# Attention scores of token tiles 2 and 3 as 32-row matmuls in row groups, two heads in two banks, in a one-core hybrid block kernel

## The chip, the cores and the metric

The kernel runs on one core of one Trainium2 chip. The metric is the device time of one execution in microseconds (us): the median of three runs.

## The reference

`x` is 8 sequences (batch entries) of 512 tokens and 256 channels, all in float32. Four residual parts follow each other: latent attention, a feed-forward part with blockwise FP4 rounding, a two-directional state-space part (Mamba), and the same feed-forward part again. The change touches the attention alone:

```
qkv = x @ c_attn_w.T + c_attn_b                 # 16 heads of 16 channels
q_lat, k_lat, v_lat = (each head) @ w.T + b      # 32 latents a head
q_lat, k_lat = rotated by position
q_for_k = q_lat @ wqk_w.T + wqk_b
att = einsum('bhql,bhkl->bhqk', q_for_k, k_lat) * 32**-0.5
att = softmax(where(causal, att, -inf))
y_lat = einsum('bhqk,bhkl->bhql', att, v_lat)
```

The contraction of the scores (`att`) is over only 32 latents.

## The kernel before, in words

**Two streams.** The state-space scans of one batch entry run as 64 units `K`. In each unit ScalarE writes two factor tiles (`factors`, L1342), GpSimd the products (`make_dBu`, L1057), VectorE runs two scans and two multiplications (L920, L927), and TensorE adds the states up with an identity matmul (`state_sum`, L1632 to L1647, recorded at L1644). Beside these units every engine advances a "side" stream, a generator of visits: the merge and second feed-forward part of the entry before, then latents, attention, first feed-forward part and preparation of the entry after. The tables `VISITS` (L152) give for each engine, and for the first, the middle six and the last entry, how many visits are made before and after each unit's own work: 128 digits in base 36. Each engine has its own queue and works in order. The attention of entry 0 runs ahead of all units, in a "front" without scans.

**Attention.** `attention_steps` (L90) lays the work out in steps. Token tiles `t` (128 queries each) see `(t+1)*128` keys. A step `S` makes scores in one PSUM bank: 4 heads for t=0, 2 for t=1, and one head for t=2 (384 keys) and t=3 (512 keys), so tiles 2 and 3 take 16 steps each of the 44. `T` and `P` steps normalize and project a finished tile; they come only before an even head. The banks rotate: step `i` uses bank `SB[i % 3]`.

At visit `i` each engine does a fixed part of several steps in flight. TensorE (L1518 to L1582): turns the probabilities of step `i-3` (L1528, recorded at L1380; waits for the exponentials of `i-3`), multiplies two finished heads with the values (L1543, in 32-column groups, when step `i-5` is an odd head), and then makes the scores of step `i`, after waiting until the exponentials of the last user of its bank, as a rule step `i-3`, are done. VectorE takes the negated maximum of step `i-1` (L785), ScalarE the exponentials of step `i-2` (L1187) and copies the turned probabilities of `i-4` (L1111).

**The scores.** The four heads of one `m` lie on the 128 partitions, 32 latents each. So that one head can be multiplied by a 128-row matmul, GpSimd spreads the queries of each tile into `qz`, with zeros in the rows of the other heads (`spread_heads`, L990 to L995, two instructions for each tile). The matmul reads all 128 rows of the keys `lat[1]`. A last bf16 matmul (L1570) adds the causal mask to the 128 columns of the diagonal and signals the step. `HEADS` (L87) puts neighbouring heads, even and odd, into different row groups of one `m`.

Of the kernel before, what the change touches and what calls it, by code (L numbers as in the profile page):

```python
# [15 lines left out]
ACT = mybir.ActivationFunctionType  # L16
# [5 lines left out]
P = 128  # L22
B, T, C = 8, 512, 256
TT = T // P
# [118 lines left out]
def mixed_with(i):  # L143
# [10 lines left out]
        "PE": "a010410104211100110301201100102004010400012020100460010623403100"  # L154
              "02202010130117106023bf014033001004730205300000011000000002001000",
        "DVE": "1000156031510121010120120001011010151001200121011112013305022312"
               "500211010133010706080c550332017300050702101010000201000002001000",
        "ACT": "g000010031230100000103110120100000430012101201120030142052041020"
               "6201101202120440068120d60071530410280103110020000000000000020010",
        "POOL": "0001d01020802011000110001030000202412010000111202024410411500005"  # L160
                "0130201007104311072830g41140271002000011010100000220202031030010",
        "SP": "zn030m100100001000010102000100000000001100003043020f901000020008"
              "0c00000000000101000001000000000000801281121010000000020000000100",
    },
    "middle": {
        "PE": "3200110000050000511100p01630130217021011221110117103011420202300"
              "30030331112120201003081815000050y3080045106100100020100001000000",
        "DVE": "300002001000006001060b086523220004402310011321012020151313121121"
               "3112210221121211111121043114071c098b1153129600011001000010000000",
        "ACT": "1030010000000000703080a66345041311210111600001010120008253011213"  # L170
               "1210311212012212002211231570027050o72107180123000001010000001100",
        "POOL": "5000010103201011157952200180340101007010202401101332170100110170"
                "3000003000520400009000600790010680ig01200001001010c0000200001011",
        "SP": "5002000d63030010200300000003020300041040290070101000000080bc0030"
              "7100000090000110011001000004ze7750000070091610000000001000000020",
    },
    "last": {
        "PE": "3004000000102010212003010058102002052020100052100312010000000000"
              "0000000000000000000000100000000000000000001000000000000000000000",
        "DVE": "1101000004010200300204031114410320121201010111334210010000000000"  # L180
               "0000000000000100000000000000000000000000000000000000000000000000",
        "ACT": "3300010100100200101062111130234202030000003052202210010000000000"
               "0000000000100000000000000000000001000000000000000000000000000001",
        "POOL": "34001000101010000011a0000280000047101000000034210100000000000000"
                "0000000000000000020000010000010100000010000001000000000000100000",
        "SP": "1200003000101045050200000130000000010001012100001000100000010001"
              "0101004100010000080000170100000000000001001000000000000000000000",
# [23 lines left out]
def hybrid_block(nc, known, d, out):  # L211

    with ExitStack() as ctx:
# [722 lines left out]
        def _(g):  # L936
# [434 lines left out]
        def _(pe):  # L1371
# [145 lines left out]

            def attention(n):  # L1518
                for i in range(ATT_N):
# [26 lines left out]
                    if i < NS:  # L1546
                        kind, t, o, ne = STEPS[i]
                        bank = SB[i % 3]
                        last = before(i, "STP", 3)
                        if kind != "N" and last >= 0:  # L1550
                            was, t_was = STEPS[last][0:2]
                            if was == "S":
                                pe.wait_ge(A.sem, A.at("exp", n, last))
                            if was == "T":
                                pe.wait_ge(V.sem, V.at("divided", n, t_was))
                            if was == "P":
                                pe.wait_ge(V.sem, V.at("attended", n, t_was))
                        if kind == "S":
# [4 lines left out]
                            if o in (0, 8):  # L1563
                                pe.wait_ge(G.sem, G.at("qz", n, t, o // 8))
                            for e in range(ne):
                                r, m = HEADS[o + e]
                                pe.matmul(psum[:, bank, e * kl:e * kl + kl], qz[:, m, r], lat[1][:, m, 0:kl],  # L1567
                                          start=(e == 0), stop=False)
                            diagonal = psum[:, bank, 0:ne * kl].rearrange("p (e k) -> p e k", k=kl)[:, :, t * P:kl]
# [196 lines left out]
```

## Time and profile before

| | us |
|---|---|
| median of 3 runs | 3628.12 |
| lowest and highest of them | 3624.86, 3631.36 |
| the profiled execution's own time | 3632.36 |
| its span in the profile | 3630.5 |
| mean granted TensorE clock in it | 0.957 of full speed |

The profiled execution is a single run; durations below come from it. PE is TensorE's matmul side, PEld its weight loads, DVE VectorE, ACT ScalarE, POOL GpSimd, SP the queue that issues transfers. A float32 matmul stands in the trace as two instructions, each with its own weight load; they are called passes here.

### The profile page before, as it was taken

The page shows a single profiled execution, that of the slowest core. Times are in us where ns is not written, and L with a number is a line of the kernel's source. Part 1 is how long each engine was busy: PE and PEld are TensorE (multiplying, and loading weights), DVE is VectorE, ACT ScalarE, POOL GpSimd, SP SyncE. Part 2 cuts the span into 40 slices and gives each one's busy share as a digit, 9 for nine tenths or more (in the row PEclk, how much of TensorE's full clock was granted, in tenths as well). Part 3 has the DMA queues.
Part 4 walks back from the last instruction along what each step waited for, and adds up shares of the span by engine and source line. Part 5 has one row for each costly group of instructions (what it writes and reads, how often), then busy time and mean ns, then how long its engine had stood idle before and what let it go on. Part 6 is the DMA issues. An engine that isn't in the chain of part 4 may idle for free.

```text
span 3630.5 us, 39849 instructions
## 1 busy us (share of the span) xinstructions
PE 3202.3 (88%) x12605; PEld 1713.4 (47%) x12605; DVE 3050.9 (84%) x4258; ACT 1985.8 (55%) x3811; POOL 2141.5 (59%) x1333
## 2 busy tenths in 40 slices
PE   7967988899888998899989999889988999888866
PEld 3642554346534464345543555445653556434324
DVE  5356988998988988898988989899898998889885
ACT  2544765447664485645754466544755458454442
POOL 2015874659545783558745496366945578356781
PEclk9988999999999999999989999999999999899989
DMA  3006654845456552745538465475546556285680
GB/s 98 1 17 242 206 189 168 286 150 187 168 183 218 191 196 100 264 166 194 198 124 278 151 197 186 141 251 174 189 136 217 199 187 204 91 276 189 240 279 22
DMA packets 203665, 649.26 MB, mean 179 GB/s; under 512 B 34237, under 2 KB 45504, under 8 KB 197312
## 3 DMA queue, kind: packets, MB, share of 16 engines
q1 hardware_dynamic: 203456, 646.72, 52.9%
q8 instruction: 101, 1.65, 0.2%
q14 instruction: 108, 0.88, 0.1%
HBM read 595.26 MB, written 51.38 MB: 178 GB/s over the span
## 4 chain that ended last, share of the span: by engine, by line
PE 58%; DVE 19%; issue 8%; ACT 6%; POOL 6%; DMA 2%; SPq 1%; POOLq 0%; DVEq 0%; ACTq 0%
PE banks L1375 22%; PE banks L1644 10%; PE banks L1567 8%; PE banks L1380 6%; PE banks L1415 5%; PE banks L1543 4%; DVE banks L920 4%; POOL sb_arena L1057 3%; DVE sb_arena L927 3%; DVE sb_arena L831 2%; DVE sb_arena L636 2%; ACT banks L1342 2%; ACT sb_arena L1111 1%; POOL sb_arena L968 1%; PE banks L1389 1%
## 5 line engine op out<-in xcount | busy, mean ns | idle before, releaser
L1057 POOL TENSOR_TENSOR sb_arena<-sb_arena 128x1024 f32<-128x1024 f32 x512 | 1208.4, 2363 | 527.4 <-PE banks L1644 378.2
L920 DVE TENSOR_TENSOR_SCAN banks<-banks,sb_arena 128x512 f32<-128x512 f32 x999 | 1170.2, 1216 | 186.7 <-ACT banks L1342 116.3
L1342 ACT ACTIVATE banks<-sb_arena,sb_neg_a 128x512 f32<-128x512 f32 x1024 | 665.6, 684 | 796.7 <-DVE sb_arena L927 788.6
L1644 PE MATMUL banks<-sb_arena,sb_ident 128*128 128x512 f32 x1740 | 869.4, 623 | 157.1 <-DVE sb_arena L927 107.2
L1111 ACT ACTIVATE sb_arena<-banks 128x512 f32<-128x512 f32 (+2 forms) x720 | 359.7, 517 | 539.9 <-PE banks L1380 413.5
L927 DVE TENSOR_TENSOR sb_arena<-banks,sb_arena 128x512 f32<-128x512 f32 x999 | 636.6, 678 | 5.9 <-DMA sb_arena<-rows_bc 5.9
L1644 PEld LDWEIGHTS banks<-sb_arena,sb_ident 128*128 128x128 f32 x1740 | 321.2, 196 | 542.8 <-issue 214.3
L1380 PE MATMUL banks<-sb_ident,sb_arena 128*128 128x128 f32 (+1 forms) x2082 | 339.1, 284 | 183.4 <-POOL sb_arena L961 67.3
L1380 PEld LDWEIGHTS banks<-sb_ident,sb_arena 128*128 128x128 f32 (+1 forms) x2082 | 240.5, 143 | 382.6 <-POOL sb_arena L968 89.1
L1375 PE MATMUL banks<-sb_w_gu,sb_arena 128*128 128x352 f32 x1024 | 353.1, 494 | 7.0 <-ACT sb_arena L1111 7.0
L1567 PE MATMUL banks<-sb_arena 128*128 128x384 f32 (+3 forms) x1024 | 351.9, 454 | 1.9 <-POOL sb_arena L978 1.9
L785 DVE TENSOR_REDUCE sb_nmax<-banks 128x1 f32<-128x512 f32 (+3 forms) x352 | 221.9, 635 | 150.6 <-PE banks L1570 149.5
L968 POOL TENSOR_TENSOR sb_arena<-sb_arena,sb_q_s 128x704 f32<-128x704 f32 x64 | 88.7, 1385 | 392.8 <-DVE sb_arena L654 335.8
L1187 ACT ACTIVATE sb_arena<-banks,sb_nmax 128x512 f32<-128x512 f32 (+3 forms) x512 | 266.5, 530 | 41.1 <-DVE sb_nmax L785 39.8
L1375 PEld LDWEIGHTS banks<-sb_w_gu,sb_arena 128*128 128x128 f32 x1024 | 203.4, 206 | 116.6 <-issue 23.7
L1375 PE MATMUL banks<-sb_arena,sb_w_lat 128*128 128x512 f32 x512 | 236.1, 604 | 10.5 <-DVE sb_arena L772 8.2
L1068 POOL TENSOR_TENSOR sb_arena<-sb_arena 128x512 f32<-128x512 f32 x154 | 196.1, 1273 | 42.5 <-DVE sb_arena L927 42.0
L1375 PE MATMUL banks<-sb_w_down,sb_arena 128*128 128x256 f32 (+1 forms) x768 | 210.0, 419 | 10.0 <-ACT sb_arena L1111 9.8
L1415 PE MATMUL banks<-sb_arena,sb_w_merge 128*128 128x512 f32 x448 | 196.1, 592 | 0.0
L1543 PE MATMUL banks<-sb_arena 128*32 128x128 f32 x2560 | 183.2, 277 | 6.7 <-ACT sb_arena L1111 6.5
L1389 PE MATMUL banks<-sb_identb,sb_zerob 128*128 128x512 bf16 x589 | 187.8, 392 | 0.0
L1375 PEld LDWEIGHTS banks<-sb_w_down,sb_arena 128*128 128x128 f32 (+1 forms) x768 | 148.9, 204 | 74.2 <-issue 26.5
(130 smaller groups left out, 4119.7 us busy)
## 6 DMA issues: line engine op xcount, KB each, us to landing
sb_arena<-rows_bc SPq DMA_DIRECT2D x1024, 512.0 KB, 4.8
kept_xc<-sb_arena SPq DMA_DIRECT2D x16, 1024.0 KB, 4.8
kept_z<-sb_arena SPq DMA_DIRECT2D x16, 1024.0 KB, 5.8
sb_arena<-kept_xc SPq DMA_DIRECT2D x64, 256.0 KB, 5.6
sb_arena<-kept_z SPq DMA_DIRECT2D x63, 256.0 KB, 5.2
kept_zs<-sb_arena SPq DMA_DIRECT2D x8, 1024.0 KB, 3.9
sb_arena<-kept_zs SPq DMA_DIRECT2D x8, 1024.0 KB, 4.9
sb_xin<-in_x SPq DMA_DIRECT2D x8, 512.0 KB, 6.0
```

Source lines behind the costliest of these rows:

```text
L920: v.tensor_tensor_scan(products if e == 1 and shared(K) else factors, factors, products, 0.0, ALU.mult, ALU.add).then_inc(V.sem, V.mark("s ...
L927: v.tensor_tensor(dBu[K % SLOTS][:, e], psum[:, e], rows_c[K % CS][:, e], ALU.mult).then_inc(V.sem, V.mark("hc", K, e))
L1057: nc.gpsimd.tensor_tensor(dBu[K % SLOTS], u[:, p % 2].unsqueeze(1).to_broadcast([P, 2, T]), rows_b[K % BS], ALU.mult).then_inc(G.sem, G.ma ...
L1111: nc.scalar.activation(dst, src, ACT.Copy).then_inc(A.sem, A.mark(*name))
L1187: nc.scalar.activation(pr[:, slot, e * kl:e * kl + kl], psum[:, SB[j % 3], e * kl:e * kl + kl], ACT.Exp, bias=nmax[:, c:c + 1], accum_out= ...
L1342: nc.scalar.activation(psum[:, e], dt[:, (K // NQ) % 2], ACT.Exp, scale=neg_a[:, s, m, 2 * q + e:2 * q + e + 1]).then_inc(A.sem, A.mark("d ...
L1375: mm = pe.matmul(dst, lhs, rhs, start=(i == 0), stop=(i == len(pairs) - 1))
L1380: mm = pe.transpose(dst, src, ident[0:src.shape[0], 0:src.shape[0]])
L1415: mm = pe.matmul(psum[:, SB[j]], w_merge[:, k, j * P:j * P + P], ycat[:, k], start=(k == 0), stop=(k == 2 * DT - 1))
L1543: mm = pe.matmul(psum[L * r:L * r + L, SB[4], m * P:m * P + P], val[:, at:at + L], prT[:, slot, c * P:c * P + P], start=(k == 0), stop=(k ...
L1567: pe.matmul(psum[:, bank, e * kl:e * kl + kl], qz[:, m, r], lat[1][:, m, 0:kl], start=(e == 0), stop=False)
L1644: mm = pe.matmul(psum[:, YB], ident[:, :], dBu[K % SLOTS][:, e], start=(q == 0 and e == 0), stop=(q == NQ - 1 and e == last))
```

## The change

For t=2 and t=3 the spread of the queries into `qz` is left out. At an even head, TensorE waits for the banks of this step and of the next one, and makes the scores of both heads straight from the 32 rows of each, head by head into two banks; then it adds the two masks. At the odd head's visit no score is made. The tables of visits are replaced as a whole: each still adds up to the same count of visits.

```
-                for t in range(1, TT):
+                for t in range(1, TT // 2):        (GpSimd: spread_heads)
...
+            def bank_free(n, last):
+                if last >= 0:
+                    was, t_was = STEPS[last][0:2]
+                    if was == "S":
+                        pe.wait_ge(A.sem, A.at("exp", n, last))
...
+            def score_alone(bank, kl, t, head):
+                r, m = HEADS[head]
+                pe.matmul(psum[:, bank, 0:kl], lat[0][L * r:L * r + L, m, t * P:t * P + P],
+                          lat[1][L * r:L * r + L, m, 0:kl], start=True, stop=False)
+            def mask_scores(bank, ne, kl, t, n, i):
...
-                        if kind != "N" and last >= 0:
+                        if kind != "N" and not (kind == "S" and ne == 1 and o % 2):
+                            bank_free(n, before(i, "STP", 3))
...
+                            elif o % 2 == 0:
+                                bank_free(n, before(i + 1, "STP", 3))
+                                score_alone(bank, kl, t, o)
+                                score_alone(SB[(i + 1) % 3], kl, t, o + 1)
+                                mask_scores(bank, 1, kl, t, n, i)
+                                mask_scores(SB[(i + 1) % 3], 1, kl, t, n, i + 1)
```

Of the new tables, those for the middle entries (VectorE's old row first, then its new one):

```
-        "DVE": "300002001000006001060b086523220004402310011321012020151313121121"
-               "3112210221121211111121043114071c098b1153129600011001000010000000",
+        "DVE": "103000210200200100250b085151621004300051000303020211330106111131"
+               "1134210313122111031102030413071b0947a052214606000001000040000000",
```

Counted through, with 91 visits ahead of the attention in a middle entry, VectorE's first and last visits of the attention fall at units 27.0 and 46.5 in the old table and at 28.5 and 46.5 in the new one; the latents begin at unit 17.0 in both.

## Rows read from the trace of the kernel before

**Rows 1.** The page: span, engines' busy time and share, chain that ended last

```profile
span 3630.5 us, 39849 instructions
PE 3202.3 (88%) x12605; PEld 1713.4 (47%) x12605; DVE 3050.9 (84%) x4258; ACT 1985.8 (55%) x3811; POOL 2141.5 (59%) x1333
PE 58%; DVE 19%; issue 8%; ACT 6%; POOL 6%; DMA 2%; SPq 1%; POOLq 0%; DVEq 0%; ACTq 0%
```

**Rows 2.** Windows over the attention of entries 0, 2; latents, attention, rest of a block

```profile
core 0: us, PE busy (x) PEld busy (x) DVE busy (x) ACT busy (x) POOL busy (x), PEclk, DMA share, GB/s
80.90:173.60 92.70, 90.81 (x658) 59.83 (x658) 33.10 (x56) 58.69 (x176) 11.36 (x6) 1.00 0.01 1
845.00:950.00 105.00, 104.22 (x694) 66.22 (x694) 89.73 (x126) 85.69 (x222) 86.71 (x53) 1.00 0.56 191
1644.00:1698.80 54.80, 54.58 (x146) 25.49 (x145) 53.54 (x67) 28.49 (x48) 46.65 (x31) 1.00 0.68 227
1803.80:1957.00 153.20, 126.31 (x389) 62.54 (x388) 129.40 (x184) 82.95 (x132) 70.97 (x45) 0.93 0.50 169
```

**Rows 3.** Chain of waits, by line, from 873 to 948 (tiles 2 and 3)

```profile
by line: PE banks L1567 36.6%; PE banks L1543 19.3%; PE banks L1380 17.7%; PE banks L1644 14.4%; PE banks L1375 10.2%; PE banks L1570 2.3%
```

**Rows 4.** PE's timeline, 904 to 914: start, duration, line; steps of t=2, t=3

```profile
904.09 0.91 PE L1567 MATMUL banks<-sb_arena 128*128 128x384 f32 x2
904.84 0.22 PE L1570 MATMUL banks<-sb_maskb,sb_identb 128*128 128x128 bf16 x1
904.90 0.50 PE L1380 MATMUL banks<-sb_ident,sb_arena 128*128 128x128 f32 x3
905.23 0.81 PE L1567 MATMUL banks<-sb_arena 128*128 128x384 f32 x2
905.88 0.22 PE L1570 MATMUL banks<-sb_maskb,sb_identb 128*128 128x128 bf16 x1
905.93 1.08 PE L1644 MATMUL banks<-sb_arena,sb_ident 128*128 128x512 f32 x2
...
908.46 0.85 PE L1543 MATMUL banks<-sb_arena 128*32 128x128 f32 x12
909.24 1.12 PE L1567 MATMUL banks<-sb_arena 128*128 128x512 f32 x2
910.20 0.22 PE L1570 MATMUL banks<-sb_maskb,sb_identb 128*128 128x128 bf16 x1
910.26 1.08 PE L1644 MATMUL banks<-sb_arena,sb_ident 128*128 128x512 f32 x2
...
911.50 1.02 PE L1567 MATMUL banks<-sb_arena 128*128 128x512 f32 x2
912.36 0.22 PE L1570 MATMUL banks<-sb_maskb,sb_identb 128*128 128x128 bf16 x1
912.42 0.50 PE L1380 MATMUL banks<-sb_ident,sb_arena 128*128 128x128 f32 x3
```

**Rows 5.** PE's groups by line and form: busy in total, mean ns

```profile
L1543 PE MATMUL banks<-sb_arena 128*32 128x128 f32 x2560 | 183.2, 277 | 6.7 <-ACT sb_arena L1111 6.5
L1567 PE MATMUL banks<-sb_arena 128*128 128x128 f32 x256 | 34.3, 277 | 1.9 <-POOL sb_arena L978 1.9
```

**Rows 6.** PEld's timeline, 895 to 898: a 1-row matmul between 128-row ones

```profile
895.72 0.29 PEld L1375 LDWEIGHTS banks<-sb_biases,sb_ones 1*128 1x128 f32 x2 [0.17 <-issue]
896.35 1.59 PEld L1375 LDWEIGHTS banks<-sb_w_proj,sb_arena 128*128 128x128 f32 x8 [0.33 <-issue]
```

**Rows 7.** ACT's exponentials, then PE's scores, 919 to 937

```profile
921.08 0.23 ACT L1187 ACTIVATION_READ_ACCUMULATOR sb_arena<-banks,sb_nmax 128x1 f32 x1
934.82 0.20 ACT L1187 ACTIVATION_READ_ACCUMULATOR sb_arena<-banks,sb_nmax 128x1 f32 x1
...
923.04 1.12 PE L1567 MATMUL banks<-sb_arena 128*128 128x512 f32 x2
933.17 1.08 PE L1567 MATMUL banks<-sb_arena 128*128 128x512 f32 x2
```

**Rows 8.** GpSimd's spread of the queries; VectorE's scans, products and maxima

```profile
L992 POOL TENSOR_TENSOR sb_arena<-sb_arena,sb_own_rows 128x1024 f32<-128x1024 f32 x64 | 121.3, 1895 | 53.4 <-PE banks L1570 53.4
L920 DVE TENSOR_TENSOR_SCAN banks<-banks,sb_arena 128x512 f32<-128x512 f32 x999 | 1170.2, 1216 | 186.7 <-ACT banks L1342 116.3 <-POOL sb_arena L1057 67.0 <-POOL sb_arena L978 1.8
L927 DVE TENSOR_TENSOR sb_arena<-banks,sb_arena 128x512 f32<-128x512 f32 x999 | 636.6, 678 | 5.9 <-DMA sb_arena<-rows_bc 5.9
L785 DVE TENSOR_REDUCE sb_nmax<-banks 128x1 f32<-128x512 f32 (+3 forms) x352 | 221.9, 635 | 150.6 <-PE banks L1570 149.5
```

More of the change, by code:

```diff
@@ L160 @@
[L160 to L163, printed above, removed]
+        "PE": "3082000128003000110130102010200011201030104000101020003020040210"
+              "4003002140141710523702100s55034000160111700100000100001010001000",
+        "DVE": "0100172020002b00111031000310110101111012100201111001010211022103"
+               "20022120350222131502340948g2045300101009020020000000000002102020",
@@ L184 @@
[L184 to L187, printed above, removed]
+        "PE": "0201401000200001190010002031305002041001301300501140000000000000"
+              "1100000000000000000000000000000000000000000000000000000000100000",
+        "DVE": "2010000401020010102123023101053130030101120213015040010000000000"
+               "0000000000000000000000000000000000000000100000000000000000000000",
@@ L998, in attention @@
                 for i in range(ATT_N):
-                    for t in range(1, TT):
+                    for t in range(1, TT // 2):
                         for a in range(2):
@@ L1516, in latents @@
                     yield
+            def bank_free(n, last):
[3 more added lines that the diff above has]
+                        pe.wait_ge(A.sem, A.at("exp", n, last))
+                    if was == "T":
+                        pe.wait_ge(V.sem, V.at("divided", n, t_was))
+                    if was == "P":
+                        pe.wait_ge(V.sem, V.at("attended", n, t_was))
+            def score_alone(bank, kl, t, head):
[3 more added lines that the diff above has]
+            def mask_scores(bank, ne, kl, t, n, i):
+                diagonal = psum[:, bank, 0:ne * kl].rearrange("p (e k) -> p e k", k=kl)[:, :, t * P:kl]
+                pe.matmul(diagonal, identb[:, :], maskb[:, :].unsqueeze(1).to_broadcast([P, ne, P]),
+                          start=False, stop=True).then_inc(E.sem, E.mark("score", n, i))
             def attention(n):
@@ L1562, in attention @@
                                 pe.wait_ge(A.sem, A.at("val", n, 1))
[L1563 to L1569, printed above, removed]
-                            pe.matmul(diagonal, identb[:, :], maskb[:, :].unsqueeze(1).to_broadcast([P, ne, P]),
-                                      start=False, stop=True).then_inc(E.sem, E.mark("score", n, i))
+                            if ne > 1:
+                                if o in (0, 8):
+                                    pe.wait_ge(G.sem, G.at("qz", n, t, o // 8))
+                                for e in range(ne):
+                                    r, m = HEADS[o + e]
+                                    pe.matmul(psum[:, bank, e * kl:e * kl + kl], qz[:, m, r], lat[1][:, m, 0:kl],
+                                              start=(e == 0), stop=False)
+                                mask_scores(bank, ne, kl, t, n, i)
+                            elif o % 2 == 0:
[4 more added lines that the diff above has]
+                                mask_scores(SB[(i + 1) % 3], 1, kl, t, n, i + 1)
                         if kind == "T":
```

48 lines of the change are left out of this document (20 added, 28 removed).

## The prediction

> **What bounds the kernel now.** I began with the page: TensorE is busy 88% of the span and VectorE 84%, and the chain that ended last runs 58% through PE and 19% through DVE [rows 1]. Averages over stages say little, so I asked for windows. In the attention of a batch entry inside the main loop PE is busy 104.22 of 105.00 us, DVE 89.73, ACT 85.69, POOL 86.71; in the front, entry 0's attention has PE at 90.81 of 92.70 with DVE at only 33.10 [rows 2]. The windows of entries 3 to 7 repeat entry 2's; entry 1's is longer (its table is "first"). So PE is the bound of this stage, and its granted clock is 1.00 throughout. The chain inside tiles 2 and 3 confirms it: it is all PE, and the score matmuls (L1567) are its largest part, 36.6% [rows 3]. A PE saving there is therefore a saving on the path, as long as no other engine ends later.
>
> **The scores, step by step.** PE's timeline gives the price of a step from its first pass to the next instruction after its mask [rows 4]. For t=3: 909.24 to 910.26 is 1.02 us for a head that follows the 32-column matmuls, 911.50 to 912.42 is 0.92 for the other; a pair costs 1.94. For t=2: 904.09 to 904.90 is 0.81, 905.23 to 905.93 is 0.70; a pair costs 1.51. Two passes without an exposed weight load take 912.36 - 911.50 = 0.86 at 512 columns and 905.88 - 905.23 = 0.65 at 384. Where the first load is exposed they take 0.96 and 0.75, so an exposed load is 0.10. A mask adds 0.055.
>
> The new pair: two passes for each head, in two row groups. No row of this trace shows two row groups at work together, so I bound it. If the second head is wholly beside the first, the pair streams as long as one head, 0.96 or 0.75. If they run one after the other, 0.86 or 0.65 comes on top. The nearest row is the other direction of tiling: the 2560 passes of 128x128 in 32-column groups, two heads alternately, keep PE busy for 183.2/2560 = 0.072 us each, against 34.3/256 = 0.134 for full passes of the same size [rows 5]. That is 1.87 times as dense, so two groups overlap almost wholly. Nor do the two passes of one head hold the other head back there: the 12 passes that begin at 908.46 are followed by the next load at 909.24, 0.78 later [rows 4]; less the 0.10 of a change of tiling (below) that is 0.68, nearer to 6 slots of 0.107 (0.43/4), 0.64, than to the 7 slots, 0.75, which passes in strict order would need. I take the full overlap.
>
> The Trainium skill (TensorE: Matmul & The Clock Gate, Part 3, The mechanism) has a rule that speaks against this: matmuls start and end in the order of the program, never past each other. By it the second head would wait for the first head's second pass, and the pair would take three pass times, not two; the time that this gives is a rival below. The 12 passes speak against it for columns; for row groups no run here shows it.
>
> Then comes a cost that before hasn't: from row groups back to the whole array for the mask. The nearest row is the 1-row bias matmul. Its loads begin at 895.72 and the next 128-row load only at 896.35, 0.63 later [rows 6]; its two passes of 256 columns stream 0.43 (half of 512's 0.86) after an exposed load of 0.10, which leaves 0.10 in which nothing is loaded ahead. After that the mask's own load is exposed, another 0.10. The way in from the 32-column matmuls costs the even head the same before and after (it is in the 0.96).
>
> Pair after, t=3: 0.96 + 0.10 + 0.10 + 2 x 0.055 = 1.27, saving 0.67. t=2: 0.75 + 0.31 = 1.06, saving 0.45. Eight pairs of each in an attention: 8 x 1.12 = 9.0 us; eight attentions: 72 us of PE's queue. This is the upper bound of the main term.
>
> **The wait that moves.** The odd head's bank was used by step i-2 (with i the even step), so the pair now waits for the exponentials of i-2 where a single score waited for those of i-3. Behind it in PE's queue stand the masks, the turns, the state sums; DVE's maxima wait for the masks. Before, the same exponentials were awaited one visit later, by the turn of i-2. I compared, for the even steps of t=2 and t=3 whose step i-2 makes scores (15 in an attention), the end of the exponentials of i-2 with the start of the score. At best they end early: 921.31 for the score at 923.04. At worst late: 935.02 for the score at 933.17 [rows 7]. In the attention of entries 2 to 7, 5 of 15 are late, by 3.6 us together; since the pair's first mask ends 0.3 later after its start than a single head's (1.27 - 0.96), four more become late and the sum is 5.4. In the front the lateness is five times 0.3, some 3.6 with the shift. Bounds: nothing, since a late one can also be met by state sums put ahead of it, and 5.4. I take 4.5 in the main loop, 2.5 in the front, near the upper ends, because DVE is busy 89.73 of 105 and a maximum can stand behind two scans (2 x 1.216 us [rows 8]).
>
> **GpSimd.** 32 of its 64 spreads go: 32 x 1.895 = 61 us of POOL [rows 8]. In the attention POOL has 18 us idle [rows 2], and DVE's scans wait for POOL's products 67.0 us in the whole run [rows 8]; bounds of the gain are nothing and 67. I take nothing, since the chain in tiles 2 and 3 holds no POOL piece [rows 3].
>
> **Maxima.** DVE idles 149.5 us for masks [rows 8]; an odd head's scores now come together with the even head's, so part of that goes. PE remains ahead of it, so it is no term of its own.
>
> **The tables.** By the diff VectorE's attention in a middle entry shrinks from 19.5 to 18 units and the latents grow by 1.5. A unit is 2 x 1.216 + 2 x 0.678 = 3.8 us of DVE [rows 8], so 5.7 us of DVE work moves per entry into a stage where DVE is busy 53.54 of 54.80 [rows 2]. That costs between nothing (it also empties the attention, where scans delay maxima) and 5.7; I take 1 per entry, nearer to nothing, because the 153 us behind the attention have 24 us of idle DVE into which other visits can be shifted [rows 2].
>
> **The sum.** Main loop: 9.0 - 4.5 - 1 = 3.5, times 7 = 25. Front: 9.0 - 2.5 = 6.5. Together 31 off the profiled execution's 3632.4: 3601. That execution is 4.2 over the median, so in terms of the runs 3628.1 - 31, or 3597; I say **3597 us**, 0.9% faster.
>
> **Rivals.**
> *The heads run one after the other (slower).* Place: the two row groups. Price: a pair costs 1.27 + 0.86 = 2.13 at t=3 against 1.94 and 1.06 + 0.65 = 1.71 at t=2 against 1.51, 0.2 more each, 16 pairs, 8 attentions: 25 us; time 3653. It decides from the point where the overlap is less than 0.2 of the 0.65 to 0.86 that the second head streams. For it: no row shows row groups together. Against it: rows 5.
> *Passes strictly in order.* If the first head's second pass must start before the second head's first, a pair takes three pass times instead of two: 0.43 or 0.33 of the saving goes, leaving 8 x (0.24 + 0.12) = 2.9 an attention, 23 in all, of which the wait leaves perhaps 10: 3618. For it: the passes of one head stand next to each other in the program. Against it: the 12 passes in 0.78 [rows 4]. This is the rule of the Trainium skill named above.
> *The wait eats the gain.* Exponentials late by 9 us an attention, twice the value taken: 3628, no change. For it: DVE and ACT are at 85% and 82% in that stage. Against: only 5 of 15 late now.
> *The new tables fit the chip worse than the old.* The upper price of the moved units, 5.7 an entry, over the 4.5 of the wait, leaves nothing, and one stall of a scan (1.2) in every second unit of the attention (9) would cost 11 more an entry, up to 3690; a few us an entry give 3635 to 3650.
>
> **Chances.** Forecast with its spread 0.60 (all of it faster by over 0.2%, which is about what a measurement of this kernel can tell from no change). In-order passes 0.10: 0.06 faster, 0.04 same. Wait 0.09: same. One after the other 0.10: slower. Tables 0.11: slower. So 0.66, 0.13, 0.21. The likeliest case's own range is 3556 (all 72 kept) to 3618. The whole range reaches from 3562, leaving out the last of the full saving, to 3645, leaving out most of serial heads and half of the bad tables.
>
> **What would show it.** Right: two L1567-like passes starting within some ns of each other, a pair in about 1.27 and 1.06 us, PE's busy time down by some 72 us less waits, L992 at 32 instructions, attention windows near 101 us and the front's near 86. Wrong: passes of a pair one behind the other; PE idle before pairs with ACT's exponentials as releaser; PE's gain present and the rest of the block (latents, preparation) longer by as much.

## The result and the profile after

| | us |
|---|---|
| before, median of 9 runs (lowest, highest) | 3628.12 (3623.16, 3631.64) |
| after, median of 9 runs (lowest, highest) | 3638.55 (3632.28, 3647.22) |
| ratio after / before, 95% interval | 1.0024 [1.0013, 1.0034] |
| after's profiled execution, its span | 3635.03, 3633.2 |
| predicted | 3597 (3562 to 3645) |

The change makes the kernel slower by 0.24%, about 10 us. 31 us less were forecast: the time lies inside the range, with the other sign. The page of after, against [rows 1]:

```profile
span 3633.2 us, 39989 instructions
PE 3138.1 (86%) x12643; PEld 1653.9 (46%) x12643; DVE 3068.5 (84%) x4258; ACT 1987.0 (55%) x3811; POOL 2087.1 (57%) x1301
PE 37%; DVE 24%; issue 14%; POOL 11%; ACT 8%; DMA 5%; SPq 1%; POOLq 0%; ACTq 0%; DVEq 0%
```

TensorE's work did shrink, by 3202.3 - 3138.1 = 64.2 us, and the span did not. The chain, 58% PE before, is 37% PE now, with more of DVE, POOL and "issue". The groups of the scores, by line and form, before's two first (L1567 is now L1532, the masks' L1570 is L1538):

```profile
L1567 PE MATMUL banks<-sb_arena 128*128 128x512 f32 x256 | 136.7, 622 | 0.0
L1567 PE MATMUL banks<-sb_arena 128*128 128x384 f32 x256 | 109.3, 516 | 0.0
L1532 PE MATMUL banks<-sb_arena 32*128 32x512 f32 x256 | 72.2, 636 | 12.6 <-ACT sb_arena L1187 11.7
L1532 PE MATMUL banks<-sb_arena 32*128 32x384 f32 x256 | 58.8, 531 | 22.6 <-ACT sb_arena L1187 18.3 <-DVE banks L920 4.0
L1538 PE MATMUL banks<-sb_maskb,sb_identb 128*128 128x128 bf16 x256 | 36.5, 224 | 0.0
L992 POOL TENSOR_TENSOR sb_arena<-sb_arena,sb_own_rows 128x1024 f32<-128x1024 f32 x32 | 60.7, 1897 | 5.0 <-PE banks L1538 5.0
L785 DVE TENSOR_REDUCE sb_nmax<-banks 128x1 f32<-128x512 f32 (+3 forms) x352 | 218.9, 633 | 128.9 <-PE banks L1538 128.4
```

The same 512 passes that were 136.7 and 109.3 us of before's PE are 72.2 and 58.8 now, and there is idle time before them that before's groups did not have. The windows that follow have their columns as in [rows 2]. The windows of [rows 2] begin with the first score, about 2 us ahead of the first exponential; here all run from the first to the last exponential. First before's, of entry 0's attention in the front and of entry 2's in the main loop:

```profile
83.00:173.60 90.60, 88.71 (x643) 57.78 (x640) 32.41 (x56) 58.69 (x176) 11.36 (x6) 1.00 0.00 1
847.10:950.00 102.90, 102.12 (x678) 64.17 (x676) 89.03 (x125) 84.58 (x220) 84.89 (x53) 1.00 0.57 195
```

Then after's, with the start of the fourth block of units as the last line:

```profile
82.30:175.70 93.40, 81.86 (x646) 53.95 (x644) 30.82 (x55) 58.68 (x176) 3.78 (x2) 0.97 0.00 1
850.40:949.80 99.40, 93.69 (x677) 57.08 (x674) 84.82 (x119) 83.34 (x218) 74.22 (x48) 1.00 0.57 187
1528.70:1545.20 16.50, 16.50 (x40) 7.28 (x39) 9.66 (x15) 4.00 (x7) 6.33 (x3) 1.00 0.96 327
```

The front's attention has become longer although PE works 6.9 us less in it. Entry 2's is shorter, with PE idle for 5.7 us of 99.4 where it was idle for 0.8 of 102.9. What the last line shows comes with the tables, below.

To see where the time went I cut every middle block (entries 2 to 7) at marks in the trace: the normalizing activations of the two feed-forward parts, the latents and the preparation, the first and last exponential, and the first scan of the next block. Means in us, worked out so for each kernel; "front" is from the first to the last exponential of entry 0, "start" the first block's first scan, "last" that of the last block to the end of the span:

```
                 start  front | merge  ffn1 latents attention gap  ffn0  prep   sum | first block  last
before           307.8   90.5 |  53.1  63.4   56.7   102.9   12.6  65.1  74.3  428.0 |   366.7     387.9
after            309.1   93.4 |  56.5  64.1   58.8    99.4   12.7  61.5  74.4  427.5 |   365.6     393.6
e1_rows_old_t.   315.2   95.6 |  52.8  63.4   56.7   110.8   12.5  65.4  74.2  435.8 |   371.0     387.0
e17_before_e.w.  312.2   94.1 |  52.8  63.4   56.7   108.2   12.6  66.3  74.4  434.3 |   370.2     387.7
e3_second_w.l.   309.2   90.5 |  55.9  64.3   58.8    98.9   12.7  61.6  74.6  426.9 |   364.1     394.9
e23_spliced_o.l. 309.9   91.9 |  52.8  63.2   59.2    99.4   12.7  61.5  74.7  423.5 |   364.9     389.6
e22_best         297.5   79.9 |  52.8  63.2   59.2    98.9   12.7  62.1  74.5  423.4 |   365.2     387.8
```

After against before: start +1.3, first block -1.1, six blocks of -0.5, last block +5.7, together +2.9 of the +2.7 between the two spans. The attention gives 3.5 back in each block and the feed-forward part ffn0 3.6; the merge, ffn1 and the latents take 3.4 + 0.7 + 2.1 of it away, and the last block, in which no attention runs, takes 5.7.

### The profile page after: what moved, and what is told of

Read it like the earlier page. It is cut to its first block, busy times and chain, and to the rows that moved or that the text cites. A ratio compares the mean times of both kernels' runs of the same rounds, so it can differ in the third digit from the quotient of the medians.

```text
span 3633.2 us, 39989 instructions
## 1 busy us (share of the span) xinstructions
PE 3138.1 (86%) x12643; PEld 1653.9 (46%) x12643; DVE 3068.5 (84%) x4258; ACT 1987.0 (55%) x3811; POOL 2087.1 (57%) x1301
## 4 chain that ended last, share of the span: by engine, by line
PE 37%; DVE 24%; issue 14%; POOL 11%; ACT 8%; DMA 5%; SPq 1%; POOLq 0%; ACTq 0%; DVEq 0%
PE banks L1375 15%; DVE banks L920 6%; PE banks L1665 5%; POOL sb_arena L1057 5%; PE banks L1380 5%; DVE sb_arena L927 4%; PE banks L1566 3%; ACT banks L1342 3%; PE banks L1532 3%; DMA sb_arena<-rows_bc 3%; DVE sb_arena L831 2%; PE banks L1415 2%; PE banks L1584 2%; DVE sb_arena L636 2%; ACT sb_arena L1111 2%
## 5 line engine op out<-in xcount | busy, mean ns | idle before, releaser
L1111 ACT ACTIVATE sb_arena<-banks 128x512 f32<-128x512 f32 (+2 forms) x720 | 359.5, 516 | 524.7 <-PE banks L1380 425.4
L927 DVE TENSOR_TENSOR sb_arena<-banks,sb_arena 128x512 f32<-128x512 f32 x999 | 635.2, 676 | 2.5 <-DMA sb_arena<-rows_bc 2.4
L1375 PE MATMUL banks<-sb_w_gu,sb_arena 128*128 128x352 f32 x1024 | 363.9, 506 | 7.1 <-ACT sb_arena L1111 6.5
L785 DVE TENSOR_REDUCE sb_nmax<-banks 128x1 f32<-128x512 f32 (+3 forms) x352 | 218.9, 633 | 128.9 <-PE banks L1538 128.4
L1375 PE MATMUL banks<-sb_w_down,sb_arena 128*128 128x256 f32 (+1 forms) x768 | 196.3, 398 | 4.0 <-ACT sb_arena L1111 2.1
L1389 PE MATMUL banks<-sb_identb,sb_zerob 128*128 128x512 bf16 x627 | 195.3, 388 | 0.0
L939 POOL TENSOR_TENSOR sb_rstd<-sb_ve,sb_minus_half 128x4 f32<-128x4 f32 x40 | 40.5, 1014 | 237.4 <-DVE sb_ve L676 234.3
L1375 PEld LDWEIGHTS banks<-sb_w_down,sb_arena 128*128 128x128 f32 (+1 forms) x768 | 138.8, 192 | 66.6 <-ACT sb_arena L1111 28.7
```

The source lines that it names most:

```text
L785: v.tensor_reduce(nmax[:, at:at + ne], psum[:, bank, 0:ne * kl].rearrange("p (e k) -> p e k", k=kl), AX.X, ALU.max, negate=True).then_inc( ...
L927: v.tensor_tensor(dBu[K % SLOTS][:, e], psum[:, e], rows_c[K % CS][:, e], ALU.mult).then_inc(V.sem, V.mark("hc", K, e))
L1111: nc.scalar.activation(dst, src, ACT.Copy).then_inc(A.sem, A.mark(*name))
L1375: mm = pe.matmul(dst, lhs, rhs, start=(i == 0), stop=(i == len(pairs) - 1))
```

## The experiments

Each edit is made to the kernel after unless it says before. "Old tables" are before's `VISITS`. Ratios are against before, with a 95% interval.

### The parts: pairs, row groups, wait, on the old tables

```
+VISITS = (before's)                                      e1, e7b
-                            elif o % 2 == 0:             e7 (new tables), e7b: one head a visit,
+                            else:                        waiting for its own bank as before
```

> The change with the tables of before. Theory A (the pairs do save, and the new tables give it back in other stages): the exponentials of an attention in the main loop span some 98 us instead of 102.9, the other stages stay as before, and the time is 3590 to 3605. Theory B (the earlier wait for exponentials eats the pairs' saving, the tables matter little): attention as long as before or longer, 3625 to 3645. Theory C (VectorE takes over as the bound inside the attention): attention shorter by some 3 us as in the changed kernel, and 3605 to 3620.

> 32-row scores, but one head at a visit, with the wait of before (exponentials of i-3) and the new tables: no overlap of heads and no early wait. TensorE pays two changes of tiling for each head, some 0.2 us times 32 an attention. Theory A (tables): slower than the changed kernel by the lost overlap, 8 x 32 x 0.45 = 100 us less the waits that go, 34: 3690 to 3720. Theory B (early wait): the waits saved make up for most of the overlap lost, 3630 to 3660.

> The same with the tables of before. It differs from the kernel before by the 32-row matmuls alone (and by 32 spreads on GpSimd). Theory A and B: 32 x 0.2 = 6 us an attention more on TensorE, 8 attentions, 3628 + 50 = 3675, less what the GpSimd spreads were worth. If GpSimd's spreads mattered, clearly under 3660.

Measured: e1 3689.3, 1.0154 [1.0130, 1.0179]; e7 3728.4, 1.0255 [1.0234, 1.0276]; e7b 3678.0, 1.0142 [1.0124, 1.0160]. None of the three theories had e1; e7 lies a little above its theory A, and e7b where both theories put it.

e7b prices the change of tiling, without the spreads on GpSimd that it makes needless. PE's timeline of e7b at t=2 has single heads of 32 rows:

```profile
915.12 0.91 PE L1532 MATMUL banks<-sb_arena 32*128 32x384 f32 x2
915.96 0.23 PE L1538 MATMUL banks<-sb_maskb,sb_identb 128*128 128x128 bf16 x1
916.03 1.08 PE L1662 MATMUL banks<-sb_arena,sb_ident 128*128 128x512 f32 x2
```

A head takes 916.03 - 915.12 = 0.91, where a step of 128 rows took 0.81 or 0.70 [rows 4]: 0.10 to 0.21 more, as the two exposed 0.10 of the prediction have it. An attention becomes 108.4 long instead of 102.9.

e1, the whole change but the tables, costs 61 us more than before. So the pairs gain nothing on the old tables, and the new tables are worth 51 us to them. One head a visit is the other way round: the new tables cost it 50 us (e7 against e7b). The stages, cut as above, tell where. A middle attention takes 110.8 us with pairs and the old tables and 99.4 with the new ones; with single heads it takes 108.4 and 108.2. Outside the attention the new tables do the same to both: the merge goes from 52.8 to 56.5 with pairs and from 52.8 to 57.5 with single heads, ffn0 from 65.4 to 61.5 and from 64.6 to 61.2. So the new tables suit the pairs in the attention, and what they cost or gain elsewhere does not come from the pairs.

The windows of two attentions in e1 also show what a lower clock costs:

```profile
1732.20:1848.00 115.80, 104.66 (x677) 62.08 (x675) 89.22 (x125) 84.69 (x220) 77.67 (x49) 0.90 0.51 173
2176.20:2284.60 108.40, 97.13 (x677) 59.22 (x675) 89.40 (x126) 84.76 (x220) 77.65 (x49) 0.97 0.54 185
```

The same 677 instructions take 7.5 us more of PE where the mean granted clock is 0.90. PE's timeline of e1 at that place:

```profile
1777.07 0.92 PE L1532 MATMUL banks<-sb_arena 32*128 32x384 f32 x4 [1.47 <-ACT sb_arena L1187]
...
1778.11 2.02 PE L1665 MATMUL banks<-sb_arena,sb_ident 128*128 128x512 f32 x2
```

The window of that state sum, with its granted clock:

```profile
1778.10:1780.10 2.00, 2.00 (x5) 0.86 (x4) 1.86 (x4) 0.32 (x2) 0.03 (x1) 0.50 0.72 281
```

The same place in the next entry's attention:

```profile
2221.07 0.91 PE L1532 MATMUL banks<-sb_arena 32*128 32x384 f32 x4 [1.48 <-ACT sb_arena L1187]
...
2222.04 1.08 PE L1665 MATMUL banks<-sb_arena,sb_ident 128*128 128x512 f32 x2
```

A pair waits 1.47 us for exponentials, and right after it a state sum takes 2.02 at a granted clock of 0.50, the lower of the two levels (1.2 of 2.4 GHz). Behind the same wait of 1.48 one entry later it takes 1.08. So such a wait was followed by the lower clock in one attention and not in the other; these runs do not show what decides it.

### The early wait

```
 before's kernel:                                                     e17
+                        if kind == "S" and ne == 1 and o % 2 == 0:
+                            (wait for the bank of step i+1 too)

-                                bank_free(n, before(i + 1, "STP", 3))     e3; e4: old tables too
                                 score_alone(bank, kl, t, o)
+                                bank_free(n, before(i + 1, "STP", 3))
                                 score_alone(SB[(i + 1) % 3], kl, t, o + 1)

-                            elif o % 2 == 0:                          e5: the pair is made at
+                            elif o % 2:                               the odd head's visit
```

> The kernel before the change, with 128-row scores one at a time, plus the one wait that the pairs bring: at an even head of tiles 2 and 3 TensorE also waits until the bank of the next step is free. No work is changed. It prices the wait by itself. The prediction's value is 4.5 us an attention in the main loop and 2.5 in the front, 35 us in all: 3665. Theory B (the wait is what ate the pairs' 72 us, and more with the old tables): as the pairs with these tables cost 61 us, the wait is worth 100 to 135 us there, less what single scores in between hide; 3690 or more. If it is under 20 us (3648), the wait isn't the cause, and the turns standing back to back are (theory D).

> The change with the wait for the second bank put behind the first head's two passes: where the exponentials are late, up to one head's passes (0.65 to 0.86 us) run ahead of the wait. TensorE's idle time before the scores was 35 us in the changed kernel. Theory B (wait): the idle time falls to some 10 us, and the time by 20 us, to 3618. Theory A (tables): the attention gets shorter by 2 us, and 3625 to 3635. Theory C (VectorE): no change, 3635 to 3642.

> The tables of before, the pairs, and the wait for the second bank put behind the first head's passes. With the early wait and the old tables the time was 3689. Theory B (the early wait is what costs): the waits before scores fall from some 140 us to 60 or less, the granted clock in the attention goes back to 1.00, and the time falls to 3630 to 3660. Rival (the pairs are late for VectorE's maxima whatever the place of the wait): 3675 to 3690.

> The pair is made at the odd head's visit, one visit later, with the new tables: its waits are then for the exponentials of i-4 and i-3 counted from that visit's i, as before the change, and the turn of the visit goes ahead of it. Theory B1 (the place of the wait in TensorE's queue costs): TensorE's idle time before scores falls from 108 us to under 30 and the time to 3605 to 3620. Theory B2 (the loop from scores over maximum and exponentials back to a bank is too long for three banks, wherever the wait stands): the same idle time reappears before the turns, and the time is 3635 to 3670.

Measured: e17 3674.3, 1.0119 [1.0098, 1.0139], between the prediction's 3665 and theory B's 3690; e3 3632.3, 1.0016 [1.0002, 1.0031]; e4 3668.5, 1.0099 [1.0081, 1.0116]; e5 3828.5, 1.0539 [1.0519, 1.0560].

e17 adds nothing but the wait, and costs 44.5 us: 5.3 in each middle attention, 3.6 in the front. Putting the wait for the second bank behind the first head's score takes 21 us off the change with the old tables (e4 against e1), between the two theories of e4. In the change itself the median is 6 us lower (e3), but the intervals of the two against before overlap. The later wait has a price of its own: in e3's trace 39 of the 128 pairs have the second head start over 0.2 us after the first (one at 891.74 takes 1.65 us in place of 0.92), in after's none. In the change itself the idle time of PE's two sides before L1532, by what ended it, is:

```profile
  ACT sb_arena L1187: 37.7, 65
  DVE banks L920: 25.5, 21
  issue: 25.3, 61
  DVE sb_nmax L785: 16.1, 14
```

The exponentials come first, with 65 waits on the two sides together, in 128 pairs. e5 gives the wait one visit more and is the worst of all, with attentions of 118 to 124 us and 113.7 in the front: a miss for the reading that only the place of the wait counts, and far over its rival's 3635 to 3670 as well. My reading is that scores made one visit later make their maxima, exponentials and turns later, and that these set free the banks that the next pair waits for: the three banks close a loop, and a later start lengthens it. In the main loop no run gives the ring more banks, so there this is argued; the front, next, has one that does.

### Banks in the front

```
+def ring(n):                      in place of SB[i % 3], for scores, maxima, exponentials
+    return (3, 4, 5, 0, 1, 2) if n == 0 else (3, 4, 5)          e10; e11: before's kernel
+    return (3, 4, 5, 0, 1) if n == 0 else (3, 4, 5)             e18, with
+def turns(n, j):
+    return (6, 2)[RING[j] % 2] if n == 0 else 6                 a second bank of turned probabilities
```

Banks 0 to 2 are used by the scans, which the front does not have. In these kernels TensorE also waits, ahead of the first unit, until entry 0's attention is done.

> The change, with the scores of entry 0's attention, which runs in the front without scans, in six banks instead of three (the three of the scans are free there). Nothing waits for a bank there. Theory B (banks): the exponentials of entry 0 span 83 us or less instead of 93.4 (90.5 before the change), since TensorE's work there fell from 90.8 to 82.3, and the time falls by about 10, to 3628. Rival (the latency through the turns and the mixing of heads, not banks): 90 or more, and no gain in time.

> The kernel before the change with the same six banks in entry 0's attention. Theory B: before the change TensorE was busy 98% there and banks cost nothing, so the exponentials span 89 to 90.5 us as before, and the time is 3628, unchanged. Rival (banks cost already before): 85 or less, and 3622.

> The change, with five score banks and a second bank for turned probabilities in entry 0's attention. With six score banks and one bank for turned probabilities its exponentials spanned 85.7 us (93.4 with three). Theory D (turns back to back wait for ScalarE's copy): 80 us or less, since TensorE waited there for these copies some 15 us. Rival (ScalarE or the mixing bounds what is left): 84 to 86.

Measured: e10 3636.7, 1.0019 [1.0002, 1.0036]; e11 3628.2, 0.9995 [0.9984, 1.0006]; e18 3630.3, 1.0005 [0.9990, 1.0020]. e11 is as expected, e10's front lies between theory B (83 or less) and the rival (90 or more), and e18's 0.6 over theory D. The front's attention goes from 93.4 to 85.7 with six banks and to 80.6 with five and two; in before it stays at 90.5 with six. So the bank wait costs the change 7.7 us there, and before nothing. The other 5.1 are a wait that the prediction did not have. PE's and ACT's timeline of after in the front, one pair of t=3 to the next:

```profile
146.34 1.13 PE L1532 MATMUL banks<-sb_arena 32*128 32x512 f32 x4
...
147.40 0.28 PE L1538 MATMUL banks<-sb_maskb,sb_identb 128*128 128x128 bf16 x2
...
147.52 0.61 PE L1380 MATMUL banks<-sb_ident,sb_arena 128*128 128x128 f32 x4
...
147.67 1.09 ACT L1111 ACTIVATE sb_arena<-banks 128x512 f32<-128x512 f32 x2
...
148.91 0.63 PE L1380 MATMUL banks<-sb_ident,sb_arena 128*128 128x128 f32 x4 [0.78 <-ACT sb_arena L1111]
...
149.47 1.07 PE L1566 MATMUL banks<-sb_arena 128*32 128x128 f32 x16
...
150.46 0.70 PE L1532 MATMUL banks<-sb_arena 32*128 32x512 f32 x2
```

There is one bank for turned probabilities. Before, the odd head's score stood between the turns of the two heads, and ScalarE copied the first out of the bank beside it. Now the turns follow each other, and the second waits 0.78 us for the copy (L1111). A pair comes every 150.46 - 146.34 = 4.12 us, of which 1.18 are scores and masks. With the second bank, PE's timeline of e18 has a pair of t=3 every 144.25 - 140.78 = 3.47:

```profile
140.78 1.13 PE L1542 MATMUL banks<-sb_arena 32*128 32x512 f32 x4
...
141.96 1.36 PE L1390 MATMUL banks<-sb_ident,sb_arena 128*128 128x128 f32 x8
143.25 1.07 PE L1576 MATMUL banks<-sb_arena 128*32 128x128 f32 x16
144.25 1.13 PE L1542 MATMUL banks<-sb_arena 32*128 32x512 f32 x4
```

The 8 turns run in one piece, and the window of e18's front attention has PE busy for 78.94 of 80.60:

```profile
84.90:165.50 80.60, 78.94 (x646) 52.60 (x644) 30.84 (x55) 58.10 (x177) 3.79 (x2) 0.99 0.01 1
```

The medians follow the front only in part, and the intervals of e10 and e18 overlap that of the change: the start of the loop moves by 9.7 us (309.1 to 299.4 in e18), but some blocks behind it are longer, with attentions of 102.3 in place of 99.4. In the main loop no bank is free, so a second bank for turned probabilities was not tried there.

### Another order in place of a bank

```
-                    (turn of i-3), (values of i-5)                   e13; e14: with e3's wait;
+                    (values of i-5), (turn of i-3)                   e15: e14, old tables;
                                                                      e16: before's kernel
+                    for part in (mixed, turned) if (tile of i-5) == 3 else (turned, mixed)    e21, with e3's wait
```

> The change, with TensorE's visit in another order: the mixing of heads (32-column matmuls) goes ahead of the turn of the probabilities, so that it stands between two turns, where the odd head's scores stood before the change; the second turn waits for ScalarE's copy out of the one bank that turned probabilities have. Theory D (besides the wait for exponentials the pair laid this copy bare, 0.78 us for each pair of tile 3 in the front): the front's attention falls from 93 to some 84 us, the main loop's from 99.4 to 95 or less, and the time to 3600 to 3620. Theory B alone (banks of the scores): the mixing only comes earlier, TensorE waits for the same exponentials later, 3630 to 3640.

> The same and the wait for the second bank behind the first head's passes. Theory D and B together: another 3 to 6 us under the run with the mixing first, 3595 to 3615, and TensorE's idle time inside the attentions nearly gone. Theory C (VectorE bounds the attention by now): no difference to the run with the mixing first.

> The same with the tables of before; without the mixing first this took 3668. Theory D: the attention of the main loop falls under the 102.9 us of before and the time under 3628. If only the new tables fit the pairs, it stays over 3640.

> The kernel before the change with the mixing first: between two turns a score of 0.7 to 1.0 us stands there anyway, so theory D expects no gain, 3620 to 3635. If it gains 10 us or more, the order of visits was worth that without the pairs, and the gain of the run with pairs isn't theirs.

> The pairs with the later second wait (3632), with the mixing ahead of the turn for tile 3 alone, where a pair's pitch fell from 4.1 to 3.0 us in the front when the mixing went first, while tile 2's rose. Theory D: tile 3 gets shorter by 8 x 0.5 us an attention and the time by 20 to 30, 3602 to 3615. Rival (TensorE waits for the exponentials that the copies delay, in any order): 3630 or more.

Measured: e13 3698.5, 1.0186 [1.0162, 1.0210]; e14 3680.9, 1.0156 [1.0132, 1.0179]; e15 3701.5, 1.0202 [1.0180, 1.0223]; e16 3647.5, 1.0048 [1.0030, 1.0065]; e21 3641.8, 1.0055 [1.0030, 1.0079].

The value matmuls ahead of the turn were to give the copy time without a bank. All five are misses for that; e15 and e21 came where their rivals put them, e13 and e16 above everything that was expected, and e14 between its two theories. Already before loses 0.5% by it, and windows of e13 show the front and entry 4's attention:

```profile
125.00:140.00 15.00, 13.58 (x58) 7.88 (x58) 2.79 (x6) 3.72 (x13) 0.00 (x0) 0.56 0.00 0
1752.50:1857.20 104.70, 94.82 (x677) 56.64 (x674) 85.51 (x121) 83.57 (x218) 74.34 (x48) 1.00 0.53 178
```

In the front PE runs 15 us at a clock of 0.56, close to the lower level. In the main loop an attention takes 104.6 in place of 99.4 at the full clock, with PE idle for 10 of it. These runs do not say which of the moved waits does it, and so the price of the bare copy in the main loop stays open.

### The tables

```
 middle entries, VectorE:                                               e20 (with e3's wait), e23 (as the change has it)
-  "103000210200200100250b085151621004300051...
+  "300002001000006001060b086523220014300051...                       units 0 to 15 as in the old table,
                                                                       unit 16 evens the count; all engines alike
 last entry: the old rows                                              e23
 e22: e23 with e3's wait and e18's banks
```

> The pairs with the wait for the second bank behind the first head's passes (3632), with the middle entries' tables spliced: the old digits for units 0 to 15 (merge and second feed-forward part), the new ones from unit 16 (latents, attention, the rest). Theory A' (the new tables give 5 us an entry back ahead of the latents: merge 54.6 to 57.5, feed-forward 61.8 to 64.1): six entries, 15 to 30 us less, 3602 to 3617. Rival (those stages are longer because of what the stages before them leave behind, not by their digits): 3625 to 3640.

> The change as it is (early wait and all), with old digits where no attention runs beside the units: units 0 to 15 of the middle entries and the whole of the last entry. By the stages of the profiles these cost 3.4 and 0.7 us an entry and 5.7 us at the end: 6 x 4.1 + 5.7 = 30 us, so 3638 - 30 = 3608, and faster than before the change. Rival (what the earlier wait costs hides behind the longer stages): 3625 or more.

> All that helped together: the wait for the second bank behind the first head's passes, the spliced tables with the old last entry, five score banks and two banks for turned probabilities in entry 0's attention. From 3614 (later wait, spliced): 5.7 us at the end and some 9 us in the front, 3598 to 3606. If the front's gain is taken back by the units behind it, 3606 to 3612.

Measured: e20 3613.8, 0.9951 [0.9936, 0.9966]; **e23 3605.9, 0.9929 [0.9910, 0.9947]**; **e22 3592.9, 0.9900 [0.9881, 0.9919]**. e20 and e23 came as expected, e22 5 us under its range.

Units 0 to 15 of a block hold the merge and ffn1 of the entry before, no attention. With the old digits there and in the last entry, and nothing else changed, the change is 26 us faster than before: 33 us less than with its own tables. What was slow stands in the timelines. The fourth block of after (SP's issue of the gate, VectorE's use of it in the merge, ScalarE's next factors):

```profile
1538.08 0.32 SPq L494 DMA_DIRECT2D sb_arena<-kept_zs  x1
...
1543.04 0.69 DVE L696 TENSOR_TENSOR sb_arena<-sb_arena,banks 128x512 f32<-128x512 f32 x1 [6.60 <-DMA sb_arena<-kept_zs]
1543.64 1.28 DVE L927 TENSOR_TENSOR sb_arena<-banks,sb_arena 128x512 f32<-128x512 f32 x2
...
1544.36 1.30 ACT L1342 ACTIVATE banks<-sb_arena,sb_neg_a 128x512 f32<-128x512 f32 x2 [7.56 <-DVE sb_arena L927]
```

The same block of before:

```profile
1537.25 0.32 SPq L494 DMA_DIRECT2D sb_arena<-kept_zs  x1
...
1540.36 1.30 ACT L1342 ACTIVATE banks<-sb_arena,sb_neg_a 128x512 f32<-128x512 f32 x2 [1.73 <-DVE sb_arena L927]
...
1542.31 0.69 DVE L696 TENSOR_TENSOR sb_arena<-sb_arena,banks 128x512 f32<-128x512 f32 x1 [1.39 <-DMA sb_arena<-kept_zs]
```

The new digits bring VectorE to its merge visit at 1543.04 - 6.60 = 1536.44, before the load of its gate is even issued; the old ones at 1540.92. The visit stands in VectorE's queue ahead of the unit's multiplication L927, and ScalarE's factors wait for that, so the scans stop: in the first 16.5 us of this block VectorE is busy for 9.66 us (the last window of after, above), and in before's, at the same place, for 14.43:

```profile
1527.80:1544.30 16.50, 16.50 (x36) 7.17 (x35) 14.43 (x24) 8.18 (x13) 6.95 (x3) 0.91 0.94 335
```

PE is busy throughout in both, with the merge's matmuls: a busy engine, but not the one that the block waits for. VectorE's idle time before L696 that this load ended, in us and times, is in the view of that line for after

```profile
  DMA sb_arena<-kept_zs: 38.3, 6
```

for before

```profile
  DMA sb_arena<-kept_zs: 7.3, 6
```

and for e23

```profile
  DMA sb_arena<-kept_zs: 7.2, 6
```

Six blocks, 31 us more, and gone with the old digits. That is the merge; the 5.7 us of the last block went with its old digits too, but which wait made them was not traced. e22 adds the later wait and the banks of the front; its windows of the front's and entry 2's attention:

```profile
83.60:163.50 79.90, 78.24 (x643) 51.70 (x640) 30.82 (x55) 57.97 (x176) 3.79 (x2) 1.00 0.00 1
836.50:935.40 98.90, 96.67 (x677) 58.29 (x674) 84.71 (x119) 83.39 (x218) 74.25 (x48) 1.00 0.56 188
```

It beats before by 1.0% and the change by 1.2%. Its gain over before is the front's 10.6 and 4.6 in each middle block. Of these 4.6, ffn0 gives 3.0, and the new tables shorten ffn0 for single heads too (e7). Before's kernel with the new or the spliced tables was not run, so how much of the 1.0% the old scores could have had by tables alone stays open.

## Why the prediction was wrong, step by step

**The bound.** PE was the bound of the attention, as read. But the sum took each microsecond of PE as one of the path, less one value for the wait, and PE is idle for 5.7 of 99.4 now.

**The scores.** Right. PE's timeline of after at t=2, entry 4:

```profile
1752.76 0.92 PE L1532 MATMUL banks<-sb_arena 32*128 32x384 f32 x4 [0.67 <-DVE banks L920]
1753.61 0.29 PE L1538 MATMUL banks<-sb_maskb,sb_identb 128*128 128x128 bf16 x2
1753.73 0.50 PE L1380 MATMUL banks<-sb_ident,sb_arena 128*128 128x128 f32 x3
```

A pair takes 1753.73 - 1752.76 = 0.97 where 1.06 was forecast, and 147.52 - 146.34 = 1.18 at t=3 where it was 1.27. In both, the four passes take 0.75 + 0.10 and 0.96 + 0.10, the two masks 0.12: of the two 0.10 put down for the way back to the whole array one is to be seen. 60 of the 64 pairs of t=2 and 58 of the 64 of t=3 take these times. By them an attention's pairs save 8 x (1.51 - 0.97 + 1.94 - 1.18) = 10.4 of PE's queue, not 9.0; PE's busy time fell by 102.12 - 93.69 = 8.4 in entry 2's attention and by 64.2 in the span, nearer to the forecast's 9.0 and 72. A single head in a row group takes 915.96 - 915.12 = 0.84 (e7b) up to its mask, two heads 0.85: the second head costs next to nothing. The rivals "one after the other" and "passes strictly in order" both fall: by the second, at t=3, the pair would take 0.43 more. The order rule of the Trainium skill (TensorE: Matmul & The Clock Gate, Part 3, The mechanism), read as three pass times for a pair, is not what these rows show for two row groups.

**The wait.** Too small. I took 7 x 4.5 + 2.5 = 34 us; alone in before it costs 44.5 (e17). I counted how late the exponentials of i-2 were in an order of work that did not yet wait for them, and not what the wait does to the exponentials that come after it. (Added up again from the trace, the lateness is 4.0 in place of 3.6 and 6.2 in place of 5.4, too little to explain it.) That each late score makes the next exponentials later too is my reading; no run separates it. In the change, the attention as a whole still came out near the forecast, 3.5 shorter (102.9 to 99.4) where 9.0 - 4.5 = 4.5 were named, but only with the new tables: with the old ones it is 110.8.

**The front.** Wrong: 6.5 us less were forecast, and it is 2.9 longer. The step that failed is the list of waits. The wait for the bank was put at 2.5 and is worth 7.7 in the change (e10), 3.6 alone in before (e17). And the list lacked ScalarE's copy out of the single turned bank, which the odd head's score had covered (5.1, e18 against e10). Of work that is taken away, one has to ask what it hid. Once both waits are gone the front is 79.9, 10.6 less than before.

**GpSimd, maxima.** Nothing speaks against their terms of nothing. POOL is busy 54 us less, and e7b, which leaves out the same spreads, came out 50 us over before, the price forecast for its tiling alone. VectorE's wait for masks went from 149.5 to 128.4; no run tests what that is worth.

**The tables.** This is the step that turned the sign. I priced them at 1 us an entry and looked only at the units that move out of the attention into the latents. That move cost 2.1 in the latents, over the 1 taken and under the bound of 5.7, and gave 3.6 in ffn0, which I had not seen. The merge, ffn1 and the last block were not looked at, though the diff replaces their digits as well: they cost 6 x (3.4 + 0.7) + 5.7 = 30 us, nearly all of the forecast's 31, and e23 gives 33 back. My rival on the tables had the right sign and time (3635 to 3650), for a stall in the attention's scans that did not come.

**The 31 us.** e23 gains 26 us over before, close to the forecast, and that is in part luck. Its spans differ from before's by +2.1 at the start, where 6.5 less were forecast, and by -4.5 in each of the six middle blocks, where 3.5 less were forecast: there the attention gives 3.5 and ffn0 3.6, and the latents take 2.5. The pairs do save PE's time, but a front that gained nothing and a gain in ffn0 that the forecast did not have offset each other.

## What to carry to other kernels

When a diff replaces a hand-made schedule as a whole, compare it stage by stage with the work that it orders, above all where the change itself has no business: here a visit moved ahead of the transfer that it needs stopped VectorE's queue, ScalarE's factors and the scans behind it. When an instruction is taken out of a queue, ask what ran beside it and now stands bare, and how many buffers the loop around it has. Test a schedule in splices, old digits in one stage and new ones in another, and with the old operation too, before judging the operation that it came with.

## What the runs showed of the hardware that was not expected

Float32 passes in two row groups, one head each into its own bank, run wholly side by side: four passes of 512 columns in 1.06 us, where two passes of one head over the whole array took 0.96 or 0.86 [rows 4], and of 384 columns in 0.85 where one head's two passes in a row group took 0.84 (e7b). One head alone in a row group takes longer than over the whole array (0.91 against 0.70 or 0.81 at 384 columns).

A short wait of PE was followed by more than its length: behind one of 1.47 us in e1 the granted clock was at its lower level, and two passes of a state sum took 2.02 us in place of 1.08. That did not happen each time: behind the same wait of 1.48 in the next entry the clock stayed at its upper level, and after's attentions of entries 2 to 7, with PE idle for 5.7 of 99.4 us and no wait over 1.31, have a clock of 1.00.
